# Moving the loads of x, the weight preparation and the tail loads of a fused attention and quantised-linear kernel

### What does this kernel compute?

```python
# x: (4, 2048, 256), 16 heads of 16
xn = layernorm(x)                                  # no affine part, eps 1e-5
q, k, v = xn @ w_q.T, xn @ w_k.T, xn @ w_v.T       # split into 16 heads
weights = softmax(q k^T / 4)                       # over 2048 keys, per batch and head
attn = concat(weights @ v) @ w_o.T
x_q = mxfp4_pseudo_quant(xn, delta_act)            # blocks of 32, scale from the block's largest value
w_q4 = mxfp4_pseudo_quant(weight, delta_w)
out = x + attn + (x_q @ w_q4.T + bias)
```

### What does the change do?

The load of chunk n + 3 is now issued behind the first store of chunk n; before, that of chunk n + 2 was issued behind the last store of chunk n - 1. At the start, VectorE takes the statistics of the second chunk behind the low weight parts, ScalarE its deviation behind the last high weight part, and GpSimd's memset of the value ones waits for the row scales. The tail loads, before issued for twelve heads in head 60 and for three in head 63, are issued one head at a time in heads 49 to 63, and GpSimd multiplies the first half of a_tail in head 57 rather than 61.

```diff
--- before.py
+++ after.py
@@ -370,12 +370,15 @@
                 sp.dma_start(qop[KR:KS, s, :], shift_rows[:]).then_inc(s_shl, 16)
 
             for n in range(NCH):
-                if n + 2 < NCH:
-                    sp.wait_ge(s_xn, TC * (n + 1))
-                    load_chunk(n + 2, n % 2)
+                if n == 0:
+                    sp.wait_ge(s_xn, TC)
+                    load_chunk(2, 0)
                 early = (n - CPB) // 2
                 for j in range(4):
                     store_part(n, j)
+                    if j == 0 and n + 3 < NCH:
+                        sp.wait_ge(s_xn, TC * (n + 2))
+                        load_chunk(n + 3, (n + 1) % 2)
                     if n >= CPB and (n - CPB) % 2 == 0 and early < SLOTS:
                         if early == 0 and j == 0:
                             for part in range(4):
@@ -438,18 +441,13 @@
                                      ).then_inc(s_al, 16)
                 if g < NG - 1:
                     load_shift(g + 1, (g + 1) % SLOTS)
-                if last and u in (0, SLOTS - 1):
-                    early = 0 if u == 0 else 1
-                    first_head, end_head = ((0, H - SLOTS), (H - SLOTS, H - 1))[early]
-                    for k in range(KK):
-                        lo, hi = max(first_head * HD, k * P), min(end_head * HD, (k + 1) * P)
-                        if lo < hi:
-                            sp.dma_start(a_tail[lo - k * P:hi - k * P, k],
-                                         attn_dram[(B - 1) * D + lo:(B - 1) * D + hi, :]
-                                         ).then_inc(s_te, 16)
-                            sp.dma_start(inv_tail[lo - k * P:hi - k * P, k],
-                                         inverse_rows((B - 1) * H + lo // HD, (hi - lo) // HD, slice(0, S))
-                                         ).then_inc(s_te, 16)
+                if g > NG - H:
+                    h = g - 1 - (NG - H)
+                    k, row = h // (H // KK), h % (H // KK) * HD
+                    sp.wait_ge(s_ast, 4 * 16 * g)
+                    sp.wait_ge(s_rst, 16 * g)
+                    sp.dma_start(a_tail[row:row + HD, k], attn_dram[(g - 1) * HD:g * HD, :]).then_inc(s_te, 16)
+                    sp.dma_start(inv_tail[row:row + HD, k], inverse_rows(g - 1, 1, slice(0, S))).then_inc(s_te, 16)
                 if g >= H:
                     sp.wait_ge(s_xe, f + 1)
                     sp.dma_start(out_flat[f * P:(f + 1) * P, :], o_tile[:]).then_inc(s_tst, 16)
@@ -492,10 +490,10 @@
                                        ).then_inc(s_xn, 1)
 
             normalise(0)
+            pool.wait_ge(s_qs, 10)
             pool.memset(vall[:, :, :, HD], 1.0).then_inc(s_v1, 1)
             normalise(1)
             pool.wait_ge(s_w, 16 * 5)
-            pool.wait_ge(s_qs, 10)
             for k in range(KK):
                 pool.tensor_scalar(wo[:, k], wo[:, k], row_scale[:, 6 + k:7 + k], 0.0, ALU.mult, ALU.add
                                    ).then_inc(s_wos, 1)
@@ -563,10 +561,12 @@
                     pool.wait_ge(s_al, 3 * 16 * (f + 1))
                     pool.wait_ge(s_xm, f)
                     pool.tensor_tensor(a_tile[:], a_raw[:], a_inv[:], ALU.mult).then_inc(s_an, 1)
-                if last and u == 1:
-                    pool.wait_ge(s_te, 4 * 16)
+                if g == NG - H + H // KK + 1:
+                    pool.wait_ge(s_te, 2 * 16 * (H // KK))
                     pool.tensor_tensor(a_tail[:, 0], a_tail[:, 0], inv_tail[:, 0], ALU.mult).then_inc(s_ta, 1)
                     pool.wait_ge(s_ta, 1)
+                if g == NG - SLOTS + 1:
+                    pool.wait_ge(s_te, 2 * 16 * (H - SLOTS))
                     pool.tensor_tensor(a_tail[0:P // 2, 1], a_tail[0:P // 2, 1], inv_tail[0:P // 2, 1], ALU.mult
                                        ).then_inc(s_ta, 1)
                     pool.wait_ge(s_ta, 2)
@@ -581,7 +581,7 @@
                     pool.tensor_tensor(o_tile[:], f_sum[:], f_second[:], ALU.add).then_inc(s_xe, 1)
                 if last and u == SLOTS - 1:
                     pool.wait_ge(s_xe, f + 1)
-                    pool.wait_ge(s_te, 6 * 16)
+                    pool.wait_ge(s_te, 2 * 16 * (H - 1))
                     pool.tensor_tensor(a_tail[P // 2:P - HD, 1], a_tail[P // 2:P - HD, 1], inv_tail[P // 2:P - HD, 1],
                                        ALU.mult).then_inc(s_ta, 1)
 
@@ -657,10 +657,10 @@
             for k in range(KK):
                 act.wait_ge(s_wtp, k + 1)
                 act.activation(w_split[:, 0, k, 0:2 * D], ps_m[:, 0, k], ACT.Copy).then_inc(s_wh, 1)
-            deviation(1)
             act.wait_ge(s_wtp, KK + 1)
             act.activation(w_split[:, 0, :, 2 * D:WD], ps_s[:, 2].rearrange("p (k n) -> p k n", k=KK), ACT.Copy
                            ).then_inc(s_wh, 1)
+            deviation(1)
 
             for n in range(NCH):
                 high(n, 0)
@@ -1125,12 +1125,12 @@
             stats_of(0)
             chunk_params(0)
             row_scales()
-            stats_of(1)
             low_x(0, 0)
             low_x(0, 1)
             low_weights()
+            stats_of(1)
+            chunk_params(1)
             amax_of(0)
-            chunk_params(1)
             def tile_params():
 
                 dve.wait_ge(s_am, NCH)
```

### What did one profiled run look like?

How to read it: one execution, slowest core, us unless ns; L and a number is a source line. 1 busy time by engine, 2 the same in 40 slices (tenths; PEclk the granted TensorE clock), 3 DMA queues, 4 the chain that set the end, 5 groups by cost and what they waited for, 6 DMA issues and landing times.

```text
span 2762.9 us, 64436 instructions
## 1 busy us (share of the span) xinstructions
PE 2652.4 (96%) x26384; PEld 749.0 (27%) x26384; DVE 2471.1 (89%) x2453; ACT 2432.2 (88%) x4669; POOL 861.8 (31%) x1380
## 2 busy tenths in 40 slices
PE   6778999999999999999999999999999999999988
PEld 3334222222222222222222222222222222222223
DVE  5555999999999999999999999999999999999971
ACT  4444999999999999999999999999999999999986
POOL 2111323333223333233332333323332333323341
PEclk9889999999999999999999999999999999999999
DMA  3332011011111111111111111111111111111201
GB/s 117 115 115 86 23 33 33 24 28 33 31 33 33 35 39 42 44 40 33 38 45 44 39 33 39 45 44 39 32 40 44 44 37 35 41 44 42 71 21 55
DMA packets 126525, 124.91 MB, mean 45 GB/s; under 512 B 42171, under 2 KB 109115, under 8 KB 125751
## 3 DMA queue, kind: packets, MB, share of 16 engines
q1 hardware_dynamic: 126231, 120.80, 15.7%
HBM read 85.59 MB, written 34.46 MB: 43 GB/s over the span
## 4 chain that ended last, share of the span: by engine, by line
PE 88%; ACT 5%; DMA 3%; DVE 2%; issue 1%; POOL 1%; SPq 0%; POOLq 0%; DVEq 0%; ACTq 0%
PE ps_o L876 40%; PE ps_s L911 36%; PE ps_m L801 3%; ACT probs L703 3%; PE ps_s L901 2%; PE ps_s L766 2%; DMA probs<-x 2%; PE ps_s L894 2%; ACT o_raw L693 1%; PE ps_m L784 1%; PE ps_s L886 1%; DVE bn L1047 1%; DMA sums<-o_raw 1%; DVE maxes L1111 0%; DVE a_tail L1072 0%
## 5 line engine op out<-in xcount | busy, mean ns | idle before, releaser
L1111 DVE TENSOR_REDUCE maxes<-ps_m 128x1 f32<-128x1024 f32 x2048 | 2354.0, 1214 | 137.0 <-PE ps_m L801 137.0
L703 ACT ACTIVATE probs<-ps_s 128x512 f32<-128x512 f32 x4096 | 2215.9, 596 | 133.8 <-PE ps_s L911 102.8
L801 PE MATMUL ps_m<-kop,qop 48*128 48x512 f16 x4096 | 1255.9, 383 | 45.2 <-DVE maxes L1111 40.5
L876 PE MATMUL ps_o<-probs,vall 128*17 128x256 f32 x16384 | 1273.1, 385 | 0.0
L911 PE MATMUL ps_s<-qop,kop 50*128 50x512 f16 x4096 | 1248.3, 382 | 19.3 <-ACT probs L703 16.8
L911 PEld LDWEIGHTS ps_s<-qop,kop 50*128 50x128 f16 x4096 | 258.7, 93 | 912.6 <-ACT probs L703 768.8
L876 PEld LDWEIGHTS ps_o<-probs,vall 128*17 128x17 f32 x16384 | 280.3, 95 | 760.6 <-issue 385.5
L801 PEld LDWEIGHTS ps_m<-kop,qop 48*128 48x128 f16 x4096 | 241.5, 94 | 87.0 <-DVE maxes L1111 65.9
L509 POOL TENSOR_SCALAR shift_unit<-negmax 128x16 f32<-128x16 f32 x64 | 13.0, 204 | 673.6 <-DVE negmax L1122 673.6
L559 POOL TENSOR_TENSOR f_sum<-f_sum,f_quant 128x256 f32<-128x256 f32 x48 | 34.7, 723 | 516.4 <-ACT f_quant L714 516.4
L628 ACT ACTIVATE split<-ps_s 128x512 f16<-128x512 f32 x64 | 38.2, 597 | 94.7 <-PE ps_s L766 94.7
(11 more groups left out here) (133 smaller groups left out, 1198.9 us busy)
## 6 DMA issues: line engine op xcount, KB each, us to landing
qop<-parts SPq DMA_DIRECT2D x384, 64.0 KB, 2.2
kop<-parts SPq DMA_DIRECT2D x384, 64.0 KB, 2.2
parts<-split SPq DMA_DIRECT2D x64, 256.0 KB, 2.2
probs<-x SPq DMA_DIRECT2D x16, 512.0 KB, 3.9
f_x<-x SPq DMA_DIRECT2D x64, 128.0 KB, 2.2
attn<-o_raw SPq DMA_DIRECT2D x252, 32.0 KB, 1.7
a_raw<-attn SPq DMA_DIRECT2D x48, 128.0 KB
a_inv<-inverses SPq DMA_DIRECT2D x96, 64.0 KB
```

Of the source, the lines that this page charges most:

```text
L703: act.activation(probs[:, (KB * g + t) % PROBS, j], score_bank(g, t, j), ACT.Exp, scale=SCALE).then_inc(s_pr, 1)
L801: mm = pe.matmul(bank, qop[MAX_ROW:MAX_ROW + KR, s, tile * P:(tile + 1) * P], kop[MAX_ROW:MAX_ROW + KR, s, (2 * p + c) * QC:(2 * p + c + 1 ...
L876: mm = pe.matmul(ps_o[32 * j:32 * j + VE, cols], value_rows(g, t), probs[:, (KB * g + t) % PROBS, j, cols], start=(t == 0 and half == 0), ...
L1111: dve.tensor_reduce(maxes[:, par, tile, p:p + 1], ps_m[:, bank], AX.XY, ALU.max).then_inc(s_mx, 1)
```

### What were the times without the change?

| | before |
|---|---|
| time, median of 3 | 2764.41 us (2759.23 to 2767.1) |
| profiled execution: time, span | 2764.78 us, 2762.9 us |
| mean granted TensorE clock | 0.987 |
| busy: TensorE, VectorE, ScalarE, GpSimd | 96%, 89%, 88%, 31% |
| chain that ended last | PE 88%, ACT 5%, DMA 3%, DVE 2% |
| 36 to 94 us: busy PE, DVE, ACT | 42.07, 31.20, 26.83 us; clock 0.88 |
| 94 to 250 us: busy PE, DVE, ACT | 126.14, 85.02, 63.22 us; clock 0.89 |
| 285 to 2580 us: busy PE, DVE, ACT | 2271.35, 2211.74, 2167.22 us; clock 1.00 |

### Faster or slower?

Change in run time: -2.2%.

The kernel after takes 2702.8 us (median of four, 2702.58 to 2704.28) against 2765.76 us, a ratio of 0.9777 with a 95% interval of 0.9762 to 0.9793: by that ratio 62 us faster. The profiled execution's span is 2700.7 us, before 2762.9. The first fence shows lines of the page after: the engines' busy time, the granted clock in tenths in 40 slices, and the chain that ended last.

What follows compares the result with a forecast made beforehand. It took late x loads in SyncE's queue to pace the projection stage and a bulk load to delay the head loop's end: 43 + 9 = 52 us off 2764.4, about 2712 us, range 2699 to 2730.

Steps and rivals of the forecast that it cites:

- late x loads: Projection stage: x loads issued behind the previous chunk's last store idled VectorE 34.9 us in eight chunks, 4.4 us each.
- The nine filling chunks: Projection stage: earlier x loads bring each filling chunk to 13.3 us, 9 x 4.2 = 38 us saved.
- The early chunks: Projection stage: four early chunks, 14.3 us each before, fall to 11.5 us, 11 us saved.
- The 6 us set aside for new waits: Projection stage: 6 of 49 us taken off because the first head's load and the maxima may become new waits.
- Fewer gaps should also lift the granted clock: Projection stage: fewer gaps should lift the granted clock of 0.88 to 0.89; no separate saving given.
- The feared other side: Earlier 512 KB loads cost 4.4 us per chunk, tail loads delay sums over 1 us each: about 2775 us; slower 0.02.
- The tail: End of head loop: twelve heads' bulk load before head 60's sums, spread over fifteen heads, hides: 9 us saved.
- The start: Kernel start: weights ready earlier but the second chunk's statistics later, about zero.

### Why was the prediction right, and where its sizes were off?

- The main cause, late x loads, was named rightly. Before, each load was issued behind the last store of the preceding chunk; VectorE's statistics had to wait for it, in the stretch of the filling chunks 34.9 us in eight waits, and TensorE waited for VectorE's maxima behind those statistics. This is the main cause of the measured 62 us: with only the loads moved behind the first store, the kernel took 2711.35 us beside 2767.84 us, 56.5 us less, and TensorE was busy in all of 94 to 200 us at a granted clock of 1.00.
- The nine filling chunks were forecast at 38 us, 17.6 down to 13.3 us each (4.2 us in the sum, where these give 4.3), and the trace gives 38.4 from the first maxima to the tile parameters. Here luck helped, since two errors hide in that agreement. The eight chunks behind the first went from 17.1 to 12.1 us each, 39.6 us together and further than the 13.3 taken; the first, which kept its wait for the first head's rows (2.28 us of landing before, 2.22 after), did not gain its share but took 1.2 us longer.
- The early chunks were forecast at 11 us and gave 16.8 together with the start. The size that was off is the 11.5 us taken for a chunk: its groups of TensorE now follow on each other, and it took 9.5 us.
- The 6 us set aside for new waits, of the first head's load and the maxima, were not needed beyond that first filling chunk. These 6 and the 5.8 us of the early chunks, less 1.6 us that the final products gave back, make up nearly all of the difference between the forecast 52 us and the measured 62. At 2702.8 us the kernel is 9 us below the 2712 forecast.
- "Fewer gaps should also lift the granted clock" held: from 0.89 (94 to 250 us before) to 1.00 (94 to 200 us after). The clock has a price of its own, but the smaller one. With extra matmuls fitted into the gaps and the loads still late, the clock rose to 0.98 there, VectorE's wait for x stayed (34.3 us), and the kernel took 2754.98 us beside 2767.54, 13 us less (8 to 18). The same loads on time bring 56.5 us, so about 43 of them, by subtraction, are the wait. Two cruder counts of extra matmuls gave only 4.4 and 6.1 us: ten per gap left the long gaps half open, 26 overran them, and both stood in a chunk without a gap. For a clock with a price 18 to 28 and 12 to 19 us had been expected of these two, and 14 of the fitted count.
- The feared other side, loads that hold up the stores and head loads behind them in the queue, did not come, nor did late sums from the small tail loads: with these alone the heads around head 60 lay 38.5 us apart. (Its 2775 us takes about 1.3 us of delay in each of the fifteen heads, net of the 9 us that the tail gains; the forecast said only "more than 1".) With each load of x behind the third store and not the first the time was the same, 2705.1 us, ratio 0.9777 in both cases. From 94 to 200 us the stores landed in 2.1 us in the median, before in 2.3; head loads of qop took 3.3 us, before 2.4, but TensorE stayed busy. What counts is that the load is issued some microseconds before VectorE asks; how many it needs was not measured more finely.
- The tail was right: 9 us forecast, 8.5 in the trace, 9.1 with the tail loads alone spread (2758.9 us beside 2767.84, ratio 0.9967). The 8 KB store of head 60's sums had stood behind the bulk load of twelve heads and took 14.12 us, so VectorE idled 6.9 us ahead of the inverse, and TensorE behind it. With the bulk load gone, that store took under 2.5 us. GpSimd's 9.1 us of multiplies, still in head 61 in that run, cost nothing.
- The start was right at about zero: alone it gave 2765.0 us beside 2767.39, ratio 0.9991 (0.9982 to 1.0001). Its trace starts the second chunk's transposes 1.6 us earlier, but the projection behind them ran at a granted clock of 0.50, before at 1.00, and the values began at 25.64 us, before at 25.68. Multiplied, the three parts' ratios give 0.9755, the whole change 0.9777; their intervals are too wide to read anything from the difference.

### What carries over to other kernels?

Where one engine's program order issues both loads and stores, look in the chain of waits for a load that comes right behind a store: a prefetch that stands behind the last store of a stage is issued only when that stage is over. It need not go to the front: here a place behind the third of four stores was as good as one behind the first. A gap on TensorE costs its length and then the slow matmuls behind it: here filling the gaps gave back about 13 us, removing them 56. Fill a gap only where the trace shows one, since extra matmuls in a chunk without a gap cost up to 5.8 us. Keep bulk loads out of the queue ahead of a small round trip that an in-order engine waits on.

### What did the runs show of the hardware?

A small store pays for what is queued ahead of it. DMA issues of the kernel before from 2612 to 2642 us (bytes each, median us to landing), and SyncE's issues in the kernel after around the same store:

```profile
out<-o_tile SPq DMA_DIRECT2D x1, 128.0 KB, 17.5
f_x<-x SPq DMA_DIRECT2D x1, 128.0 KB, 17.5
```

```profile
2563.11 0.55 SPq L397 DMA_DIRECT2D sums<-o_raw  x1
...
2565.57 0.42 SPq L405 DMA_DIRECT2D o_sum<-sums  x1
```

The load of the sums waits for their store, so that store took under 2.5 us after the change, against 14.12 us, and 14.85 with the loads of x alone moved, where the bulk load stood; two 128 KB transfers behind the bulk took 17.5 us, against 1.7 and 2.2 us in the median after (2555 to 2600 us). The Trainium skill, DMA: Bandwidth & Descriptors, "Queues, rings and completion order", says that each DMA engine takes the descriptors of a queue's ring in order; these landings agree.

GpSimd's memset can hold up a tiny VectorE operation. Kernel before, VectorE and GpSimd in order of time:

```profile
10.73 1.95 DVE L1083 TENSOR_SCALAR r_bits<-r_exp 128x2 int32<-128x2 int32 x1
...
10.75 1.91 POOL L495 MEMSET vall<- 128x1024 f32 x1
```

Kernel after:

```profile
10.73 0.15 DVE L1083 TENSOR_SCALAR r_bits<-r_exp 128x2 int32<-128x2 int32 x1
...
11.88 1.22 DVE L1095 TENSOR_TENSOR y_tail<-y_tail,row_scale 128x1024 f32<-128x1024 f32 x1
...
11.90 1.91 POOL L494 MEMSET vall<- 128x1024 f32 x1 [1.10 <-DVE row_scale L1093]
```

Two elements per partition took 1.95 us and ended 0.02 us after the memset; with the memset moved they took 0.15. The tensor_tensor that now runs beside the memset takes 1.22 us, as it did without one (1.23). The Trainium skill, SBUF — State Buffer, "Who interferes with whom", says that a tensor_scalar in a two-port mode and a GpSimd operation exclude each other on a shared port pair, and that a VectorE operation with two SBUF inputs contends only with GpSimd operations that read. The tensor_tensor's row agrees, and so does the tensor_scalar's if it ran in a two-port mode, which no row shows.

The final products, the same 24 matmuls behind the same waits, took 5.45 us in the kernel before and in the traces of the loads alone, the loads behind the third store and the start alone, but 7.09 us after the change, 7.08 with the tail loads alone and 6.95 to 8.37 in the three with extra matmuls. At their start the granted clock was 1.00 before (2747 to 2750 us) and 0.57 after (2683 to 2686 us). What TensorE did ahead of them tells the two courses apart. In order of time, before:

```profile
2741.35 2.98 PE L967 MATMUL ps_m<-wo,a_tail 128*128 128x256 f32 x8 [2.74 <-POOL a_tail L585]
```

After:

```profile
2677.51 1.99 PE L967 MATMUL ps_m<-wo,a_tail 128*128 128x256 f32 x8 [2.73 <-POOL a_tail L585]
```

Both kernels idled 2.7 us ahead of these eight. In each of the four traces with 5.45 us the eight were slow (2.57 to 3.52 us) and the idle time ahead of the 24 was short (1.4 to 1.7 us); in each of the other five the eight were fast (1.99 us), the idle time was 3.1 us, and the 24 were slow. Slow eights cost nothing, because the 24 wait for a DMA; slow 24 cost 1.5 to 2.9 us. The loads behind the third store, whose end is the same program as after the change, had 5.45, so the 1.6 us can't be put to the change.
